# Third attention's key spreading behind the 8-bit product, two norms in a chain per stream, expert biases in one stacked matmul, last expert product in halves

### What does this kernel compute?

```python
x = x + _L0_xattn_ref(_layernorm(x), ctx, mask0, ...)       # attention, self attention, gelu ffn, their norms
x = x + _L0_ffn_ref(_layernorm(x), weight, bias)            # norm 4, then the 8-bit product:
    x_mat = quantize_e4m3(x2d, SCALE).astype(jnp.float16)
    w_mat = quantize_e4m3(weight, SCALE).astype(jnp.float16)
    out2d = (x_mat @ w_mat.T).astype(jnp.float32) + bias
x = x + _L1_xattn_ref(_layernorm(x), ctx, ctx, mask1, ...)  # norm 5; keys of the third attention come from ctx
x = x + _L1_ffn_ref(_layernorm(x), W_experts, b_experts, W_router, b_router)   # norm 6, then:
    router_weights = softmax(x @ W_router.T + b_router), all but the top 2 set to 0
    expert_out = jnp.einsum('bsd,eod->bseo', x, W_experts) + b_experts
    return jnp.einsum('bseo,bse->bso', expert_out, router_weights)
```

### Which lines change?

Four things are changed. The key spreading of the third attention comes behind the 8-bit product in the order of all engines, and the counts of filler around it are others. Norms 4 and 5 are worked out as norms 1, 2 and 6 already are: statistics, variance and power for stream 0, then for stream 1. The expert weights are put, as low part, high part and high part, into columns of one tile (two small VectorE steps per stream, between the sums of the first and the second expert pair), transposed at once and multiplied in one rounded fp32 matmul per stream with stacked biases (high, high, low), which are split on VectorE during the third attention. The fourth expert pair of stream 1 is two products of 256 columns, the second into another bank, and VectorE takes stream 0's two sums before stream 1's.

```diff
-        scores += [("negmax", a, 1)] + ex(0, 0, 1) + [("mt", a, 1)] + ex(1, 0, 1) + pv(0, 0, 1)
+        scores += [("negmax", a, 1)] + ex(0, 0, 1) + [("mt", a, 1)] + ([("b_split",)] if a == 2 else []) + ex(1, 0, 1) + pv(0, 0, 1)
...
-    + [("stats", 4), ("aggr", 4), ("rstd", 4), ("k_lo",), ("ks", 2, 0), ("norm", 4), ("z_fp8",), ("ffn8",), ("ex_hi", 1)]
+    + [("stats", 4), ("aggr", 4), ("rstd", 4), ("k_lo",), ("norm", 4), ("z_fp8",), ("ffn8",), ("ks", 2, 0), ("ex_hi", 1)]
...
-    + layernorm(6) + [("z_t", 6), ("x_copy",), ("router",), ("route",), ("expert", 0), ("expert", 1), ("w_t",), ("expert", 2),
+    + layernorm(6) + [("z_t", 6), ("x_copy",), ("router",), ("route",), ("expert", 0), ("w_stack",), ("expert", 1), ("w_t",), ("expert", 2),
...
+SPLIT_NORMS = (1, 2, 4, 5, 6)
...
-    ('k', 2): (1, 0), ('x_add',): (5, 5), ('vproj', 2): (2, 0), ('z_fp8',): (3, 0), ('ffn8',): (11, 0), ('z_t', 5): (28, 0), ('q', 2): (5, 0),
+    ('k', 2): (1, 0), ('x_add',): (6, 8), ('z_fp8',): (1, 0), ('ffn8',): (8, 0), ('z_t', 5): (17, 0), ('q', 2): (5, 0),
...
-        b_ex = sb("b_ex", [NE, D])
+        b_rows = sb("b_rows", [BIAS_ROWS, D])
+        b_hl = sb("b_hl", [BIAS_ROWS, D], F32R)
...
+            eng.wait_ge(preset, N_PRESET)
+            for i in range(3):
+                eng.dma_start(b_rows[i * BIAS_STEP:i * BIAS_STEP + NE, :], b_experts).then_inc(b_in, 16)
...
+                if s == 1:
+                    eng.wait_ge(last_summed, 1)
                 eng.dma_start(out[tile(s), :], X[:, s, :]).then_inc(c.counted("stored", s, 16), 16)
...
+            g.memset(b_rows[:, :], 0.0).then_inc(preset, 1)
+            for t in STREAMS:
+                g.memset(w_stack[t][:, :].bitcast(F32), 0.0).then_inc(preset, 1)
...
-                        if n in ATT_OF_NORM:
+                        if n in SPLIT_NORMS:
                             g.tensor_tensor(rstd[:, s:s + 1], ve[:, s:s + 1], half_neg[:, s:s + 1], ALU.pow).then_inc(rstd_ready, 1)
-                    if n not in ATT_OF_NORM:
+                    if n not in SPLIT_NORMS:
                         g.tensor_tensor(rstd[:, :], ve[:, :], half_neg[:, :], ALU.pow).then_inc(rstd_ready, 1)
...
                         v.bn_stats(stats[:, s, :], source(ph[1], s)).then_inc(c.counted("dve_step", s), 1)
-                        if ph[1] in ATT_OF_NORM:
+                        if ph[1] in SPLIT_NORMS:
...
+                elif name == "b_split":
+
+                    r = slice(2 * BIAS_STEP, 2 * BIAS_STEP + NE)
+                    eng.wait_ge(b_in, 48)
+                    v.tensor_copy(b_hl[:, :], b_rows[:, :]).then_inc(b_split, 1)
+                    eng.wait_ge(b_split, 1)
+                    v.tensor_tensor(b_hl[r, :], b_rows[r, :], b_hl[r, :].bitcast(F32), ALU.subtract).then_inc(b_split, 1)
+                elif name == "w_stack":
+
+                    for s in STREAMS:
+                        both_hi = w_stack[s][:, BIAS_STEP:].rearrange("p (g r) -> p g r", r=NE)[:, 0:1 + BIAS_STEP // NE:BIAS_STEP // NE, :]
+                        v.tensor_copy(both_hi, scr[s][:, 7, :].unsqueeze(1).to_broadcast([P, 2, NE])).then_inc(c.counted("dve_step", s), 1)
+                    for s in STREAMS:
+                        eng.wait_ge(*c.own(s))
+                        v.tensor_tensor(w_stack[s][:, 0:NE], scr[s][:, 7, :], w_stack[s][:, BIAS_STEP:BIAS_STEP + NE].bitcast(F32), ALU.subtract).then_inc(
+                            c.counted("stack_ready", s), 1)
...
+                elif ph == ("expert", 3):
+
+                    for s in STREAMS:
+                        if c.news("bank_full", s, JOB_OF[ph] + 1):
+                            eng.wait_ge(sems["bank_full"][s], JOB_OF[ph] + 1)
+                        b = bank[s][JOB_OF[ph] % RING]
+                        eng.wait_ge(*c.own(s))
+                        v.scalar_tensor_tensor(X[:, s, :], b[:, 0:D], scr[s][:, 7, 6:7], X[:, s, :], ALU.mult, ALU.add).then_inc(
+                            c.counted("dve_step" if s == 0 else "dve_read", s), 1)
+                        if s == 0:
+                            eng.wait_ge(*c.own(s))
+                            v.scalar_tensor_tensor(X[:, s, :], b[:, D:2 * D], scr[s][:, 7, 7:8], X[:, s, :], ALU.mult, ALU.add).then_inc(
+                                c.counted("dve_read", s), 1)
+                        else:
+
+                            eng.wait_ge(last_half, 1)
+                            eng.wait_ge(*c.own(s))
+                            v.scalar_tensor_tensor(X[:, s, :], obank[s][:, 0:D], scr[s][:, 7, 7:8], X[:, s, :], ALU.mult, ALU.add).then_inc(last_summed, 1)
...
                     for s in STREAMS:
                         eng.wait_ge(sems["x_summed"][s], 1)
-                        keep_up(s, ph, free(s, ("ks", 2, 0)))
+                        keep_up(s, ph, free(s, ("z_fp8",)))
...
+                elif ph == ("expert", 3):
+                    def product(o, s, a, b):
+                        for k in range(KC):
+                            for i, part in enumerate(weight_parts("ex3", k, a, b)):
+                                mm(o, feat_hi[:, k, tile(s)], part, start=k == i == 0, stop=False)
+                        for k in range(KC):
+                            last = mm(o, feat_lo[:, k, tile(s)], weight_parts("ex3", k, a, b)[0], start=False, stop=k == KC - 1)
+                        return last
+                    fill(product(free(0, ph)[:, :], 0, 0, 2 * D), 0, ph)
+                    fill(product(free(1, ph)[:, 0:D], 1, 0, D), 1, ph)
+                    eng.wait_ge(sems["bias_read"][1], 1)
+                    product(obank[1][:, 0:D], 1, D, 2 * D).then_inc(last_half, 1)
...
-                        tr(obank[s][0:NE, 0:P], scr[s][:, 7, :], ident).then_inc(c.counted("wt_full", s), 1)
+                        tr(obank[s][0:BIAS_ROWS, 0:P], w_stack[s][:, :].bitcast(F32), ident).then_inc(c.counted("wt_full", s), 1)
                 elif name == "b_experts":
+                    eng.wait_ge(b_split, 2)
                     for s in STREAMS:
                         eng.wait_ge(sems["wt_copied"][s], 1)
-                        mm(obank[s][:, 0:D], wt[s][:, :], b_ex[:, :], start=True, stop=True).then_inc(c.counted("bias_full", s), 1)
+                        mm(obank[s][:, 0:D], wt[s][:, :], b_hl[:, :], start=True, stop=True).then_inc(c.counted("bias_full", s), 1)
```

More of the change, by code:

```diff
@@ L49 @@
 MASK_HI_ROW, MASK_LO_ROW = 0, 32
+BIAS_STEP = 32
+BIAS_ROWS = 2 * BIAS_STEP + NE
 W_COLS = {}
@@ L180 @@
 ATT_OF_NORM = {1: 0, 2: 1, 6: 2}
+SPLIT_NORMS = (1, 2, 4, 5, 6)
 def rstd_count(n, s):
-    return sum(2 if m in ATT_OF_NORM else 1 for m in range(n)) + (s + 1 if n in ATT_OF_NORM else 1)
+    return sum(2 if m in SPLIT_NORMS else 1 for m in range(n)) + (s + 1 if n in SPLIT_NORMS else 1)
 Z_COUNT = {0: 1, 3: 2, 4: 3, 5: 4, 6: 5}
@@ L235 @@
            "fp16_ready", "feat_rounded", "feat_split", "gelu_split", "logits_ready", "expl_ready", "weights_ready",
-           "wt_full", "wt_copied", "bias_full", "x_summed")
+           "stack_ready", "wt_full", "wt_copied", "bias_full", "bias_read", "x_summed")
 class Counter:
@@ L336, in build @@
         scr1 = both("scr1", [P, 8])
-        wt = both("wt", [NE, P])
+        w_stack = both("w_stack", [P, BIAS_ROWS], F32R)
+        wt = both("wt", [BIAS_ROWS, P], F32R)
         absorb = both("absorb", [P, 2])
@@ L382, in build @@
         x_in = one("x_loaded")
+        b_in, b_split = one("expert_biases_loaded"), one("expert_biases_split")
+        last_half, last_summed = one("last_half_full"), one("last_half_summed")
         ex_hi_ready, ex_lo_ready = one("expert_weights_rounded"), one("expert_weights_split")
@@ L392, in build @@
         setup_done = one("setup_steps")
-        N_LATE = 5
-        PRESET_BUSY, PRESET_MASK, PRESET_TABLE, PRESET_SELECT, PRESET_POWER, PRESET_PADS, N_PRESET = 1, 2, 3, 5, 6, 12, 14
+        N_LATE = 4
+        PRESET_BUSY, PRESET_MASK, PRESET_TABLE, PRESET_SELECT, PRESET_POWER, PRESET_PADS, N_PRESET = 1, 2, 3, 5, 6, 12, 17
         def W(name, k, a, b):
@@ L449, in _ @@
                              (w8_raw[:, :, :], w8_t.rearrange("(k p) f -> p k f", p=P)),
-                             (rb[:, :], router_b.partition_broadcast(P)), (b_ex[:, :], b_experts)):
+                             (rb[:, :], router_b.partition_broadcast(P))):
                 eng.dma_start(dst, src).then_inc(late_in, 16)
+            eng.wait_ge(preset, N_PRESET)
+            for i in range(3):
+                eng.dma_start(b_rows[i * BIAS_STEP:i * BIAS_STEP + NE, :], b_experts).then_inc(b_in, 16)
             for g in range(8, len(W_GROUPS)):
@@ L731, in _ @@
                         eng.wait_ge(sems["wt_full"][s], 1)
-                        a_.activation(wt[s][:, :], obank[s][0:NE, 0:P], ACT.Copy).then_inc(c.counted("wt_copied", s), 1)
+                        a_.activation(wt[s][:, :], obank[s][0:BIAS_ROWS, 0:P], ACT.Copy).then_inc(c.counted("wt_copied", s), 1)
         @block.vector
@@ L777, in _ @@
```

(17 more changed lines are left out.)

### What does the profiler show before the change?

One profiled execution on the slowest core, in us unless ns is written; L12 is line 12 of the kernel. 1 busy time (PEld: TensorE's weight loads), 2 busy tenths in 40 slices (PEclk: granted clock), 3 DMA queues, 4 the chain that ended last, 5 costly groups with the idle time before them and its releaser, 6 DMA issues.

```text
span 138.6 us, 2673 instructions; the slowest of 8 cores (138.2 to 138.6 us)
## 1 busy us (share of the span) xinstructions
PE 127.8 (92%) x1010; PEld 105.2 (76%) x1010; DVE 83.6 (60%) x280; ACT 62.0 (45%) x139; POOL 44.1 (32%) x64
## 2 busy tenths in 40 slices
PE   6997999999979879999999997999999999999990
PEld 6877986588868756658799996997776668887760
DVE  2536285447144997943776999653395234789653
ACT  4224637678258248765227708481603651220000
POOL 8400740008999200000550002606000998340000
PEclk9999999999999999999999999999999999999999
DMA  3899998900000195000000000000000000000002
GB/s 102 149 289 302 342 352 273 331 19 0 0 0 0 50 340 222 5 0 0 0 0 5 0 0 0 7 0 0 0 0 5 2 0 0 0 5 0 0 0 76
DMA packets 3888, 9.96 MB, mean 72 GB/s; under 512 B 1231, under 2 KB 2212, under 8 KB 3236
## 3 DMA queue, kind: packets, MB, share of 16 engines
q1 hardware_dynamic: 3732, 9.78, 22.0%
q10 hardware_dynamic: 144, 0.02, 0.1%
HBM read 9.53 MB, written 0.26 MB: 71 GB/s over the span
## 4 chain that ended last, share of the span: by engine, by line
PE 64%; DVE 22%; ACT 4%; POOL 3%; issue 3%; DMA 3%; DVEq 0%; POOLq 0%
PE ring L1104 9%; PE ring L1094 8%; PE ring L1395 6%; PE obank L1115 5%; PE ring L1203 4%; DVE mxv L886 4%; PE ring L1198 4%; PE ring L1261 3%; DVE stats L770 3%; PE ring L1231 3%; PE ring L1399 3%; DMA X<-in_x 3%; PE ring L1269 3%; PE ring L1143 2%; PE ring L1292 2%
## 5 line engine op out<-in xcount | busy, mean ns | idle before, releaser
L1094 PE MATMUL ring<-busy 128*128 128x256 f32 x176 | 30.0, 314 | 1.9 <-POOL busy L470 1.1
L1094 PEld LDWEIGHTS ring<-busy 128*128 128x128 f32 x176 | 25.1, 209 | 3.6 <-issue 1.2
L646 ACT ACTIVATE probs<-ring 77x512 f32<-77x512 f32 (+1 forms) x32 | 16.9, 596 | 6.5 <-PE ring L1269 6.2
L492 POOL TENSOR_TENSOR rstd<-ve,half_neg 128x1 f32<-128x1 f32 x6 | 3.3, 554 | 35.9 <-DVE ve L777 35.9
L507 POOL TENSOR_TENSOR w_lo<-w,w_hi 128x512 fp32r<-128x512 f32 x8 | 10.0, 1284 | 11.0 <-DVE mpad L904 11.0
L886 DVE TENSOR_REDUCE mxv<-ring 128x2 f32<-128x512 f32 x16 | 10.0, 686 | 3.4 <-PE ring L1234 3.4
L603 ACT ACTIVATE q_hi<-ring,col 128x256 fp32r<-128x256 f32 (+1 forms) x12 | 4.9, 426 | 12.5 <-PE ring L1104 12.2
L860 DVE SCALAR_TENSOR_TENSOR q_lo<-ring,col,q_hi 128x256 fp32r<-128x256 f32 (+1 forms) x12 | 4.8, 420 | 8.8 <-ACT q_hi L603 8.7
L536 POOL TENSOR_TENSOR w_lo<-w,w_hi 128x512 fp32r<-128x512 f32 x8 | 9.9, 1280 | 0.0
L1203 PE MATMUL ring<-q_lo,sel 128*128 128x256 f32 (+1 forms) x48 | 9.3, 290 | 0.6 <-DVE q_lo L860 0.5
L1198 PE MATMUL ring<-q_hi,sel 128*128 128x256 f32 (+1 forms) x48 | 9.3, 291 | 0.2 <-ACT q_hi L603 0.2
(11 more groups left out here) (188 smaller groups left out, 279.4 us busy)
## 6 DMA issues: line engine op xcount, KB each, us to landing
w<-in_weights SPq DMA_DIRECT2D x4, 1024.0 KB, 11.8
w<-in_weights SPq DMA_DIRECT2D x6, 256.0 KB, 9.3
w<-in_weights SPq DMA_DIRECT2D x2, 768.0 KB, 12.8
row<-in_rows SPq DMA_DIRECT2D x1, 1408.0 KB, 10.4
X<-in_x SPq DMA_DIRECT2D x1, 256.0 KB, 3.6
w_raw<-in_w_t SPq DMA_DIRECT2D x1, 256.0 KB
out<-X SPq DMA_DIRECT2D x2, 128.0 KB, 1.8
ctx_raw<-in_ctx SPq DMA_DIRECT2D x1, 77.0 KB
```

The costliest lines, as they stand in the source:

```text
L646: a_.activation(probs[s][0:np_, 2 * (gb % 2) + row_half(s, ph[3]), :], b[0:np_, :], ACT.Exp, scale=QSCALE).then_inc(c.counted("act_read", ...
L1094: mm(b[:, 0:2 * P], busy[:, 0:P], busy[:, :], start=True, stop=True)
```

### What were the times without the change?

| What | Value |
|---|---|
| time, median of 3 runs | 140.98 us (140.97 to 141.54) |
| the profiled execution's own time, its span | 140.48 us, 138.6 us (cores 138.2 to 138.6) |
| PE busy | 127.8 us, 92% |
| DVE busy | 83.6 us, 60% |
| ACT busy | 62.0 us, 45% |
| POOL busy | 44.1 us, 32% |
| chain that ended last, by engine | PE 64%, DVE 22%, ACT 4%, POOL 3% |
| filler matmuls (L1094) | x176, 30.0 us busy, 9% of the chain |
| granted TensorE clock, slowest core | 1.0 |

### Did it help?

The kernel now needs 0.95% less time.

| | before | changed |
|---|---|---|
| median of 17 runs each | 141.15 us | 139.82 us |
| ratio of the times | 1 | 0.9905, 95% interval 0.9875 to 0.9934 |
| span of core 3 in the profile | 138.2 us | 137.0 us |

The kernel became about 1.3 us faster: in the direction of the forecast, but less than the 2.1 us that were summed, and 139.82 lies just above the range's upper end of 139.8. The profiled execution of the changed kernel was a disturbed one, so its rows are read on core 3, which ran undisturbed and came to norm 1's statistics at 30.08 us, before the change at 30.09 us.

The account below looks back on a forecast made before the run. Bound by a serial path around norms 4 and 5, then from the router on by TensorE and finally VectorE's last sums; 0.9 + 0.4 + 0.8 = 2.1 us gained, so 138.9 us, range 138.3 to 139.8.

Parts of the forecast that it names:

- First stage: Around norms 4 and 5: key spreading behind the 8-bit product, fewer fillers and norms per stream gain 0.9 us for the whole.
- the 8-bit product would start 0.85 us earlier: Around norms 4 and 5: with key spreading off the path and 8 fillers, its start moves from 90.81 to about 89.95.
- slightly later: Norms 4 and 5: stream 1 is served slightly later, as VectorE takes its small steps one by one; no separate size given.
- Chains per stream: Norms 4 and 5 worked out stream by stream: stream 0 is served earlier, stream 1 slightly later; no separate size given.
- Biases: Expert bias product behind norm 6: 0.8 us gained by faster matmuls, 0.4 us given back by a wait, net 0.4 us.
- The wait of the transposes for the stacking: Behind norm 6: stacking is done near 128.4, where TensorE transposed at 127.94; this gives back 0.4 us.
- The faster product: Expert bias matmuls on TensorE: two single-pass matmuls take 0.24 us instead of 1.06 us for plain fp32, 0.8 us gained.
- End: After the last expert product: VectorE has one sum left instead of three sums in 1.27 us, 0.8 us gained.
- one sum of 0.48 us: Behind the last matmul: the only VectorE sum left, estimated at 0.48 us with its start-up.
- The prediction's rival: Norm 4 onward: fewer fillers and a gap lower TensorE's granted clock for several microseconds, about 142 us; chance of slower 0.04.
- a gap of over 1 us: TensorE ahead of norm 4's transposes: an idle gap of over 1 us that, with fewer fillers, could lower its granted clock.
- The splitting of the biases on VectorE: During the third attention: it falls into an idle stretch of VectorE and costs nothing.

### Why the prediction had the direction right, and the gain 0.8 us too high

The forecast was a gain of 2.1 us and a time of 138.9 us; the gain was 1.33 us and the time 139.82 us. Three parts had been added up: the first stage around norms 4 and 5, the biases and the end.

**What made the kernel faster.** The part behind norm 6, that is the rounded bias product and the last product in halves, and next to nothing else. From norm 6's statistics to the end the kernel takes 19.76 us where it took 21.04 us (median over the cores), 1.28 us less, against 1.33 us between the two median times (141.15 and 139.82 us). With the whole first stage put back (key spreading, norms and fillers as before, biases and halves as changed) the kernel took 139.55 us beside 140.91 us for the kernel before on the same chip, the same ratio of 0.991 as the full change.

**First stage: put at 0.9 us, measured 0.03 us. This is the step that failed.** The prediction reasoned that the 8-bit product would start 0.85 us earlier once the key spreading and three fillers were out of its way. That mechanism exists: with norms 4 and 5 worked out for both streams together, but the new order and fillers kept, the stretch from norm 3's to norm 6's statistics fell from 34.87 to 34.01 us and the kernel took 138.66 us. In the changed kernel the stretch is 34.84 us, and the product starts 0.43 us earlier on core 3. The step that failed is that working out the two norms in a chain per stream would make stream 1 only "slightly later", at a price of nothing in the sum. The prediction counted VectorE's small steps and did not ask what GpSimd does meanwhile. GpSimd adds a bias row to X of stream 0 as soon as stream 0 is normalized, 0.72 to 0.75 us long. While both streams were normalized back to back, that addition found stream 1's normalization already running. With a chain per stream, stream 1 waits for its own power (the variance to the power of -1/2, worked out on GpSimd), the addition is no later than the normalization, and the normalization of stream 1 takes 0.88 us in norm 4 and 0.84 us in norm 5, where it takes 0.41 us alone. With one wait added, which holds GpSimd's addition back until both streams are normalized, and nothing else changed, both normalizations took 0.41 us, the 8-bit product started 0.89 us earlier than before the change, and the kernel took 138.81 us: 0.81 us less than the changed kernel by the traces (34.03 against 34.84 us), about 0.65 us by the ratios to the kernel before (0.9859 against 0.9905). That is the missing term, shown by one added wait.

The Trainium skill, page "SBUF — State Buffer", section "Who interferes with whom", states the rule: VectorE and GpSimd share a pair of SBUF ports, `tensor_scalar` can run in a mode that takes both of VectorE's pairs, and "Whoever issues first gets the shared pair for the whole instruction". This case agrees in the order (GpSimd first and VectorE 0.84 us; VectorE first and 0.41 us each). It doesn't show a full block to the end: the normalization ended at 94.49 us, 0.15 us behind the addition's end at 94.34 us in the record (93.59 and 0.75 us), and not a whole 0.41 us behind it. The Trainium skill, page "Perfetto Trace Analysis", section "GPSIMD Engine Instruction", calls the span of a GpSimd instruction in a hardware profile unreliable, which may be the difference. That the ports and not something else are what the two contend for was not tested by itself; that running together is what costs the time was.

**Chains per stream.** The prediction took them as a gain for stream 0. They are one: in norm 5 stream 0's normalization starts 1.50 us behind the norm's statistics (92.80 and 91.30 us), where it started 2.04 us behind them before the change (93.69 and 91.65 us). But the next step, the query projection, needs both streams, so only the later stream counts. Without the collision the two forms of the norm came out equal, 34.03 and 34.01 us.

**Biases: put at 0.4 us net, measured 0.59 us.** The expert weights and biases are now stacked and multiplied in one rounded pass in place of plain fp32. The wait of the transposes for the stacking was forecast at 0.4 us and is 0.36 us (10.44 against 10.08 us from norm 6's statistics). The faster product was put at 0.8 us. The bias matmuls themselves take 0.23 us from start to start in place of 1.05 us, so 0.82 us less; the stretch from them to the last matmul's end is 0.90 us shorter (3.22 against 4.12 us), as the four high-part matmuls behind the plain ones took 1.04 us from start to start where the same four of the next product took 0.94 us, and the halves cost TensorE 0.03 us; and 0.05 us more lie just ahead of them (3.04 against 3.09 us). With the last product whole again, so that of the part behind norm 6 the biases alone are left, the traces are 0.58 us shorter than before behind norm 6 and the time is 0.86 us shorter.

**End: put at 0.8 us, measured 0.67 us in the traces and about 0.5 us in the times.** The last expert product of stream 1 is done in two halves, so that VectorE can add up most of it before the last matmul ends. The prediction thought that one sum of 0.48 us would be left behind that matmul, and took VectorE as waiting for it. It is not waiting. From 130.88 us, when the third pair's product is there, it works off nine operations in 3.81 us with hardly a pause, and at the last matmul's end, 133.90 us, it is still in the sum before the last. So 0.80 us are left behind TensorE and not 0.5 us, against 1.31 us before; the store behind it is 0.16 us shorter. With the last product whole again the kernel took 140.05 us, and the 1.31 us came back; with the halves in, and only the first stage put back, it had taken 139.55 us on the same chip.

**The other side.** The prediction's rival was that the granted clock would fall, with fewer fillers and a gap of over 1 us ahead of norm 4's transposes. It did not: it is 1.00, the higher of its two levels, in the whole stretch from norm 3 to norm 6 on core 3. The gap was 0.57 us and not over 1 us; the other idle times of TensorE there are 0.84 and 0.52 us, and the profile has 164 fillers where it had 176. What a longer gap would have done was not tried. The splitting of the biases on VectorE, put at nothing, cost nothing: with the first stage put back and the split in, norm 3 to norm 6 took 34.86 us against 34.87 us before.

In sum, 0.03 + 0.59 + 0.67 = 1.29 us, where 0.9 + 0.4 + 0.8 = 2.1 us had been written. The biases came out 0.19 us above their term and the end 0.13 us below its own, so that these two misses nearly cancel, which is luck; the 0.87 us that the first stage fell short are the miss.

### What carries over to other kernels?

When a chain is cut into one per stream, look at what the other engines start on the first stream's signal: here a GpSimd addition off the critical path slid in ahead of VectorE's next normalization and doubled its time, and the cure was one wait that holds the addition back. Where the next step needs both streams, price the later one only. And before a tail is priced as "the last operation behind the last matmul", add up what the engine behind TensorE still has in its queue.

### What did the runs show of the hardware?

- A VectorE normalization of 128x256 fp32 from SBUF to SBUF takes 0.41 us alone, 0.84 us when it starts 0.06 us after a GpSimd addition of the same size, and 0.88 us when it starts together with one. The other way round, GpSimd's two additions took 1.52 us when the first started beside VectorE's normalization, and 1.43 us behind it.
- GpSimd's power of one column takes 0.54 to 0.55 us in norms 4 and 5, and 0.66 to 0.71 us when it runs beside VectorE's normalization or its key step; two columns at once take 0.69 to 0.71 us. Two powers one after another thus cost more than one for both.
- A plain fp32 bias product of 8 rows takes 1.05 us for both streams from start to start (four matmuls in the record), the rounded one of 72 rows 0.23 us (two). With nine times the rows a matmul of 256 columns took 0.12 us, as long as a filler with 128 rows.
- In the profiles of the kernel before, the changed one and its four variants the input of 256 KB landed 2.7 to 4.0 us after it was issued, differently from core to core and run to run. This can stay in the span to the end: in the profile of the changed kernel core 4 began norm 0 0.73 us later than core 3, and its span is 0.7 us longer (137.7 and 137.0 us).
